# A selective-scan loop: one pass for softplus, paired Silus, a named activation table, and another split of the drives

### Which function is being tuned?

```python
xz = x @ W_in
x_m, z = jnp.split(xz, 2, axis=-1)
x_m = _silu(conv(x_m, conv_w) + conv_b)
dt_low, Bc, Cc = jnp.split(x_m @ W_x, [DT_RANK, DT_RANK + D_STATE], axis=-1)
dt = jax.nn.softplus(dt_low @ W_dt + b_dt)
dA = jnp.exp(dt[..., None] * -jnp.exp(A_log))
# scan over the 2048 tokens: s = dA * s + (dt * Bc) * x_m, for each channel and state
y = jnp.einsum('blms,bls->blm', states, Cc) + x_m * D
y = (y * _silu(z)) @ W_out
```

### Which lines change?

- Softplus: before, VectorE clamped v + b_dt into SBUF, ScalarE took Exp and Ln, TensorE made v a second time, and VectorE took the larger of v and the logarithm. Now ScalarE reads v from PSUM with Abs, takes exp(-|v|) and ln(1 + it), and VectorE adds max(v, 0) from the same PSUM bank. The bias comes in as a 65th row of the matmul.
- The Silus of u and z are made in pairs, and after them ScalarE loads the table that holds both Exp and Ln by name.
- Drives of 16 states: VectorE 8, ScalarE 4, GpSimd 4 (before 10, 6, 0).
- The steps at which pieces are issued and used move with this.

```diff
--- before.py
+++ after.py
@@ -70,9 +70,9 @@
         w_tap = sb("w_tap", [P, KC, CH])
         w_x = sb("w_x", [P, KB, R + 2 * NS])
         w_all = sb("w_all", [P, KB, P])
-        w_dt = sb("w_dt", [R, CH])
+        w_dt = sb("w_dt", [R + 1, CH])
         w_out = sb("w_out", [P, KB, DM])
-        chan = sb("chan", [P, 3, KB])
+        chan = sb("chan", [P, 2, KB])
         skip = sb("skip", [P, KB, P])
         decay_rate = sb("decay_rate", [P, KB, NS])
         pick_r = sb("pick_r", [P, NS, P], F32R)
@@ -89,6 +89,7 @@
         b_split = sb("b_split", [P, NCHUNK, CHUNK], F32R)
         low_c = sb("low_c", [P, CHUNK])
         low = low_c[0:R]
+        low_1 = low_c[0:R + 1]
         c_rows = low_c[C_AT:C_AT + NS]
         carry = sb("carry", [P, KB, NS])
         decay = sb("decay", [P, RING, CHUNK])
@@ -167,12 +168,14 @@
 
 
 
-        BY_ACT, BY_POOL = (5, 7, 9, 11, 13, 15), ()
+        BY_ACT = ((4, 7, 10, 13), (1, 5, 9, 13))
+        BY_POOL = ((6, 9, 12, 15), (3, 7, 11, 15))
         EARLY = 3
+        PAIRS_AT = (9, 12, 15, 18)
 
         def maker(n):
-            s = n % NS
-            return "act" if s in BY_ACT else "pool" if s in BY_POOL else "dve"
+            g, k, s = place(n)
+            return "act" if s in BY_ACT[k] else "pool" if s in BY_POOL[k] else "dve"
 
         def made(n, *by):
 
@@ -184,24 +187,20 @@
         def beside(g):
             last = g + 1 == CHUNKS
             out = [("turn", 0, 0, t, (0,)) for t in range(TB)] if g == 0 else []
-            out += [("v", g, 1, t, (3,)) for t in range(TB)]
+            out += [("v", g, 1, t, (1,)) for t in range(TB)]
             if g:
-                out += [("back", g - 1, 1, t, (4,)) for t in range(TB)]
-                out += [("out", g - 1, 0, t, (5 + t,)) for t in range(TB)]
-            out += [("again", g, 1, t, (7,)) for t in range(TB)]
-            out += [("turn", g, 1, t, (9,)) for t in range(TB)]
-            u_at = ((10, 10, 11, 11), (12, 12, 13, 13), (14, 14, 15, 15), (16, 17, 17, 18))
-            z_at = (11, 13, 16, 19)
-            for i in range(KB * TB):
+                out += [("back", g - 1, 1, t, (5,)) for t in range(TB)]
+                out += [("out", g - 1, 0, t, (6 + t,)) for t in range(TB)]
+            out += [("turn", g, 1, t, (8,)) for t in range(TB)]
+            for i, at in enumerate(PAIRS_AT):
                 if not last:
-                    out.append(("u", g + 1, i % KB, i // KB, u_at[i]))
-                out.append(("z", g, i // TB, i % TB, (z_at[i],)))
+                    out.append(("u", g + 1, i % KB, i // KB, (at, at, at + 1, at + 1)))
+                out.append(("z", g, i // TB, i % TB, (at + 2,)))
             out += [("back", g, 0, t, (21,)) for t in range(TB)]
             if not last:
                 out += [("mixed", g + 1, 0, t, (22 + t,) * KB) for t in range(TB)]
-                out += [("v", g + 1, 0, t, (25,)) for t in range(TB)]
-                out += [("bT", g + 1, 0, 0, (26,))]
-                out += [("again", g + 1, 0, t, (28,)) for t in range(TB)]
+                out += [("bT", g + 1, 0, 0, (25,))]
+                out += [("v", g + 1, 0, t, (26,)) for t in range(TB)]
                 out += [("turn", g + 1, 0, t, (30,)) for t in range(TB)]
             return [(kind, chunk, k, t, tuple(PERIOD * g + at for at in when))
                     for kind, chunk, k, t, when in out]
@@ -210,19 +209,33 @@
         START += [("mixed", 0, 0, t, ()) for t in range(TB)]
         START += [("bT", 0, 0, 0, ())]
         START += [("v", 0, 0, t, ()) for t in range(TB)]
-        START += [("again", 0, 0, t, ()) for t in range(TB)]
         PIECES = START + [piece for g in range(CHUNKS) for piece in beside(g)]
         FINISH = [("back", CHUNKS - 1, 1, t, ()) for t in range(TB)]
         FINISH += [("out", CHUNKS - 1, 0, t, ()) for t in range(TB)]
         PIECES += FINISH
-        SOFTEN_0, SOFTEN_1 = 25 + ACT_LATER, 3 + ACT_LATER
-        DTU_0, DTU_1 = 28 + DVE_LATER, 7 + DVE_LATER
+        SOFTEN_0, SOFTEN_1 = 26 + ACT_LATER, 1 + ACT_LATER
+        RAISE_0, RAISE_1 = 28, 3
+        DTU_0, DTU_1 = RAISE_0 + 1, RAISE_1 + 1
+
+        def taken_at(piece):
+
+            kind, g, k, t, when = piece
+            if kind == "u":
+                return when[-1] + 1 + ACT_LATER
+            return 1 if (kind, g, k) == ("turn", 0, 0) else when[-1] + ACT_LATER
+
+        def used_at(piece):
+
+            kind, g, k, t, when = piece
+            if kind == "v":
+                return when[-1] + (RAISE_1 - 1 if k else RAISE_0 - 26)
+            return when[-1] + DVE_LATER
 
         def count_of(kind, g, k, t):
 
             if kind == "bT":
                 return g + 1
-            if kind in ("v", "again", "z", "back", "turn"):
+            if kind in ("v", "z", "back", "turn"):
                 return (g * KB + k) * TB + t + 1
             return (g * TB + t) * KB + k + 1 if kind == "u" else g * TB + t + 1
 
@@ -249,12 +262,13 @@
                              x[b, c * CHUNK:(c + 1) * CHUNK].rearrange("(i p) d -> p i d", p=P)
                              ).then_inc(x_loaded[g], 16)
             for out, source in ((w_x[:], W_x.rearrange("(k p) n -> p k n", p=P)),
-                                (w_dt[:], W_dt),
+                                (w_dt[0:R], W_dt),
+                                (w_dt[R:R + 1], b_dt.rearrange("(o c) -> o c", o=1)),
                                 (w_out[:], W_out.rearrange("(k p) n -> p k n", p=P)),
                                 (decay_rate[:], A_log.rearrange("(k p) s -> p k s", p=P))):
                 sp.dma_start(out, source).then_inc(w_loaded, 16)
             with nc.allow_non_contiguous_dma(reason="a few scalars of each channel"):
-                for n, source in enumerate((conv_b, D, b_dt)):
+                for n, source in enumerate((conv_b, D)):
                     sp.dma_start(chan[:, n, :], source.rearrange("(k p) -> p k", p=P)
                                  ).then_inc(w_loaded, 16)
 
@@ -269,6 +283,8 @@
 
         @block.gpsimd
         def _(pool):
+            pool.memset(low_c[R:R + 1], 1.0).then_inc(ones_row, 1)
+            pool.wait_ge(ones_row, 1)
             pool.memset(w_all[:], 0.0).then_inc(constants, 1)
 
             pool.memset(pick, 0.0).then_inc(constants, 1)
@@ -357,7 +373,7 @@
                 elif kind == "mixed":
                     if g and t == 0:
                         act.wait_ge(c_stored, 16 * g)
-                        act.wait_ge(v_again, KB * TB * g)
+                        act.wait_ge(v_summed, KB * TB * g)
                     act.wait_ge(mixed_summed, count_of(*piece[:4]))
                     act.copy(low[:, span], bank[0:R]).then_inc(low_ready, 1)
                     act.copy(b_split[B_AT:B_AT + 32, g % 2, span], bank[B_AT:B_AT + 32]).then_inc(b_high, 1)
@@ -391,8 +407,13 @@
 
             def soften(g, k):
 
-                act.wait_ge(clamped, count_of("v", g, k, TB - 1))
-                act.activation(dt[:, k, :], dt[:, k, :], ACT.Exp).then_inc(dt_exp, 1)
+                for t in range(TB):
+                    number = PIECES.index(next(p for p in PIECES if p[:4] == ("v", g, k, t)))
+                    act.wait_ge(v_summed, count_of("v", g, k, t))
+                    act.activation(dt[:, k, t * BANK:(t + 1) * BANK], psum[:, PIECE + number % 2, :],
+                                   ACT.Abs).then_inc(dt_abs, 1)
+                act.wait_ge(dt_abs, count_of("v", g, k, TB - 1))
+                act.activation(dt[:, k, :], dt[:, k, :], ACT.Exp, scale=-1.0).then_inc(dt_exp, 1)
                 act.wait_ge(dt_exp, KB * g + k + 1)
                 act.activation(dt[:, k, :], dt[:, k, :], ACT.Ln, bias=1.0).then_inc(dt_log, 1)
 
@@ -413,6 +434,7 @@
                 if piece[:4] == ("u", 0, 0, 1):
                     take_turned(2)
                 take(piece, number)
+            act.preload_act_table_set("natural_log_exp_and_others")
             act.activation(decay_rate[:], decay_rate[:], ACT.Exp).then_inc(rate_exp, 1)
             soften(0, 0)
 
@@ -420,7 +442,7 @@
             for n in range(STEPS):
                 g, k, s = place(n)
                 if s == 0:
-                    act.wait_ge(dt_ready, count_of("again", g, k, TB - 1))
+                    act.wait_ge(dt_ready, count_of("v", g, k, TB - 1))
                 before = n - RING
                 if before >= 0:
                     act.wait_ge(scanned, before + 1)
@@ -433,9 +455,13 @@
                                scale=decay_rate[:, k, s:s + 1]).then_inc(decay_ready, 1)
                 if n >= HALF and s == TAKE_Y:
                     take_y(n // HALF - 1)
+                silu = False
                 for number, piece in enumerate(PIECES):
-                    if piece[4] and piece[4][-1] + ACT_LATER == n:
+                    if piece[4] and taken_at(piece) == n:
                         take(piece, number)
+                        silu = silu or piece[0] in ("u", "z")
+                if silu:
```

(33 more changed lines are left out.)

### What did one profiled run look like?

One profiled execution on the slowest core, in us unless ns is written; L12 is line 12 of the kernel. 1 busy time (PEld: TensorE's weight loads), 2 busy tenths in 40 slices (PEclk: granted clock), 3 DMA queues, 4 the chain that ended last, 5 costly groups with the idle time before them and its releaser, 6 DMA issues. The chain is left out here.

```text
span 998.2 us, 12259 instructions
## 1 busy us (share of the span) xinstructions
PE 699.9 (70%) x3935; PEld 492.2 (49%) x3935; DVE 651.0 (65%) x1273; ACT 534.6 (54%) x1001; POOL 520.7 (52%) x412
## 2 busy tenths in 40 slices
PE   4868987989889898788766654788705650478860
PEld 2455556755567555576554334556505420455650
DVE  6588888978989789899995786022206778602220
ACT  1479998689886898868853660132204280013220
POOL 5056667666576656768683300668640230066864
PEclk9979998889988898898896955689856885578995
DMA  4224334434344343434433413123323024012332
GB/s 129 87 102 152 130 128 148 147 127 148 133 144 136 139 146 132 143 133 163 153 128 101 145 41 91 45 32 43 35 21 90 1 55 129 2 43 33 44 35 21
DMA packets 60074, 96.11 MB, mean 96 GB/s; under 512 B 6392, under 2 KB 40224, under 8 KB 60000
## 3 DMA queue, kind: packets, MB, share of 16 engines
q1 hardware_dynamic: 48192, 85.67, 26.3%
q0 software_dynamic: 11264, 8.66, 6.7%
q10 hardware_dynamic: 560, 1.05, 0.4%
HBM read 81.99 MB, written 13.37 MB: 96 GB/s over the span
## 5 line engine op out<-in xcount | busy, mean ns | idle before, releaser
L323 POOL TENSOR_TENSOR product<-state,c_all 128x1024 f32<-128x1024 f32 x128 | 302.0, 2369 | 191.2 <-DVE state L555 176.9
L555 DVE TENSOR_TENSOR_SCAN state<-decay,m_psum 128x1024 f32<-128x1024 f32 x64 | 145.4, 2281 | 14.2 <-ACT decay L432 5.8
L555 DVE TENSOR_TENSOR_SCAN state<-decay,carry,m_psum 128x1024 f32<-128x1024 f32 x64 | 148.7, 2340 | 7.5 <-ACT decay L432 2.8
L702 PE MATMUL m_psum<-ident,product 128*128 128x128 f32 x1024 | 149.5, 293 | 3.3 <-POOL product L323 3.3
L432 ACT ACTIVATE decay<-dt,decay_rate 128x1024 f32<-128x1024 f32 x128 | 145.3, 1144 | 2.8 <-DVE state L555 2.4
L702 PEld LDWEIGHTS m_psum<-ident,product 128*128 128x128 f32 x1024 | 124.2, 151 | 33.7 <-issue 27.1
L802 POOL DMA_INDIRECT f_got<-f_table,f_tokens x64 | 62.0, 969 | 149.8 <-DVE f_tokens L1168 121.4
L389 ACT ACTIVATE drive_T<-dtu_T,b_T 128x128 f32<-128x128 f32 x384 | 121.7, 389 | 15.0 <-PE m_psum L728 13.6
L538 DVE TENSOR_TENSOR m_psum<-m_psum,dtu 128x1024 f32<-128x1024 f32 x80 | 97.3, 1216 | 26.0 <-PE m_psum L718 25.6
L1335 ACT ACTIVATE f_hidden<-f_psum,shared_b_T 128x512 f32<-128x512 f32 x64 | 43.9, 687 | 119.7 <-PE f_psum L1373 111.5
L718 PE MATMUL m_psum<-b_split,pick_r 64*128 64x512 f32 x160 | 64.1, 483 | 25.7 <-DVE state L555 25.4
(11 more groups left out here) (191 smaller groups left out, 1106.0 us busy)
## 6 DMA issues: line engine op xcount, KB each, us to landing
c_all<-c_dram SPq DMA_DIRECT2D x128, 512.0 KB, 3.7
f_table<-f_rows SPq DMA_DIRECT2D x2, 2176.0 KB, 10.6
X<-in_L_attn_a_x SPq DMA_DIRECT2D x4, 512.0 KB
f_w_raw<-in_L_ffn_fc2s SPq DMA_DIRECT2D x1, 2048.0 KB, 15.4
between<-f_f SPq DMA_DIRECT2D x1, 2048.0 KB, 8.8
X<-between SPq DMA_DIRECT2D x4, 512.0 KB
out<-f_f SPq DMA_DIRECT2D x1, 2048.0 KB, 9.7
f_got<-f_table,f_tokens POOLq DMA_INDIRECT x64
```

The source lines that it names most:

```text
L323: pool.tensor_tensor(product[:, n % RING, :], state[:, n % RING, :], c_all[:, n % RING, :], ALU.mult).then_inc(product_ready, 1)
L555: dve.tensor_tensor_scan(state[:, n % RING, :], decay[:, n % RING, :], pair(n).rearrange("p a t -> p (a t)"), 0.0 if starts_batch(g) else ...
L702: last = pe.matmul(psum[:, Y + i // BT, i % BT * P:(i % BT + 1) * P], product[:, n % RING, i * P:(i + 1) * P], ident[:], start=False, stop ...
```

### How long did it take before?

| | |
|---|---|
| median of 3 executions | 1000.58 us (999.71 to 1001.28) |
| profiled execution | 1000.11 us, span 998.2 us |
| busy in the span: PE, DVE | 699.9 us (70%), 651.0 us (65%) |
| busy in the span: ACT, POOL | 534.6 us (54%), 520.7 us (52%) |
| granted TensorE clock, mean of the span | 0.815 of full speed |

### Faster or slower?

The edit saved 1.3% of the run time.

| | before | after |
|---|---|---|
| median | 1001.35 us (999.71 to 1002.5, 8 executions) | 988.45 us (985.33 to 990.2, 7 executions) |
| ratio, 95% interval | | 0.9868 (0.9851 to 0.9885) |
| profiled execution, span | 1000.11 us, 998.2 us | 987.59 us, 985.9 us |

A forecast was written before the change was run, and what follows sets the result against it. VectorE was taken to bound the scan loop, TensorE a close second. Minus 31 us of work, minus 4 us of decay waits and plus 3 us of new waits sum to minus 32 us: 968 us, range 952 to 993 us.

The forecast's parts named there:

- VectorE sets the pace: Scan loop: VectorE, busy 425.6 of 488 us, bounds it, with TensorE a close second at 407.0 us.
- the 31 us forecast: VectorE in the scan loop: 19.5 us of multiplications and 11.9 us of clamps go, 31 us of its work.
- the subtraction of the 16 moved multiplications: VectorE's drives: 16 of 80 multiplications of 1.216 us leave it, taking 19.5 us off the loop.
- its term for waits: VectorE's waits: minus 4 us for decays, plus 3 us for GpSimd's products and the softplus result.
- VectorE's waits for decays: VectorE waiting for ScalarE's decays, 2.8 us in the row shown: should mostly vanish, counted as minus 4 us.
- GpSimd's load: GpSimd in the loop: 32 drives add 76 us and bring it to 394 us, the same as VectorE's.
- the softplus result: VectorE takes it at the step at which ScalarE makes it; part of 3 us of new waits.
- the price of a product: GpSimd's 32 drives: each costs as much as its product, 2.369 us, 76 us in all.
- The forecast danger: GpSimd's drives take twice a product: GpSimd needs 470 us, the loop 500 us, the kernel about 1012 us.
- the slower outcome: Whole kernel slower by over 0.2%, chance 0.11; strongest way there was GpSimd drives at twice a product, about 1012 us.
- 12 us of clamps: Softplus on VectorE: the 16 clamps of 0.742 us go, 11.9 us.
- 4 us of decay waits: VectorE's waits for ScalarE's decays: minus 4 us, as ScalarE ends near 320 us.

### Why was the prediction right in direction and wrong in size?

**The main cause.** The change has two parts that work against each other. One moves drives, the inputs dt * u * B of the scan, from VectorE and ScalarE to GpSimd; it is called the split. The other is the softplus, the Silus and their tables. The one-pass softplus with the paired Silus and the named table gains 20 us: with it and the old split of the drives the kernel took 982.0 us, against 1002.3 us before (ratio 0.9801, 0.9785 to 0.9818). The new split of the drives then loses about 7 us: the whole change stands at a ratio of 0.9868 (0.9851 to 0.9885). The new split alone, on the kernel before, took 1016.1 us, 14 us more than without it. The forecast had counted about 16 us of gain for each part: the first was undervalued by 4 us, and the second overvalued by about 23 us.

**What bounds the loop.** It was forecast that VectorE sets the pace and that work taken from it shortens the loop one for one. Its busy time did fall by 29.3 us, close to the 31 us forecast, but its idle time in the loop rose from 53.9 to 69.5 us. The step that failed is the subtraction of the 16 moved multiplications, 19.5 us, from the loop in full, with its term for waits: 3 us of new waits less 4 us of old ones were forecast, and they came to 15.6 us more. The old ones, VectorE's waits for decays, hardly shrank (8.6 to 7.5 us). The forecast also named the places wrongly: it looked at GpSimd's load and at the softplus result, while GpSimd was idle 85 us of the changed loop and VectorE waited 3.5 us for that result.

**Why the new split costs time with two buffers.** ScalarE's and GpSimd's drives share two buffers for the transposed drive, and a buffer comes free when TensorE has transposed what is in it. With six such drives in a half of 16 steps, ScalarE's drives waited 13.6 us for TensorE in the kernel before, and with eight in the changed kernel 60.5 us. Not all of this is the split's: with the old split and the rest of the change the wait was 36.0 us, and with the split alone 66.8 us. The number of such drives and the states that they fall on changed together and were not taken apart. ScalarE then has little lead over VectorE, and brings the copy of the summed y out of PSUM, which stands behind its drives in its order, late. TensorE stands still for this copy, with the next broadcast behind it: the fifth step of each second-block half went from 5 to 5.5 us to 9 to 10.5 us, 18 us over the four chunks. With a third buffer, and no other difference, ScalarE's wait fell to 13.0 us and the kernel took 972.0 us instead of 988.5. The fourth and fifth steps of the second-block halves together, 35.5 us over the four chunks in the kernel before and 53.1 in the changed one, took 40.2 us with it. Copying y one step earlier, ahead of the pair of Silus, only moved the wait to the step before it in three chunks of four; in the last one it took 6 us off (48.4 us over the four). So the buffer accounts for most of it, 13 of 18 us; some is left, since the fifth step still took 7.6 to 7.8 us with three buffers, against 5.2 to 5.5 us in the first three chunks with the old split.

A lower TensorE clock has a small part in this. The 16 matmuls behind the copy took 2.05 us in the first chunk, at full clock, and 2.90, 3.58 and 3.78 us in the others, in part or all at half clock; the fifth step took 8.9 us in the first chunk and 9.9 to 10.5 us in the others. From these differences I estimate the clock's share at 4 of the 18 us. Over the loop the mean granted clock is 0.89 before and after.

**Whether the split pays with enough buffers.** With three buffers the new split took 972.0 us and the old one 973.8 us, with overlapping intervals (0.9677 to 0.9709, and 0.9688 to 0.9751). VectorE did 18.1 us less work (388.7 against 406.8 us) and the loop was 0.8 us shorter, so that work came back as idle time. Most of it came back in the second-block halves: their first five steps took 19.8 us with either split in the first three chunks, although the new one has two multiplications less there, and the fifth was the longer by what the second and the fourth had saved. VectorE's multiplications waited 26.0 us for broadcasts with the new split and 15.6 us with the old one, and its scans 9.5 us against 4.8 us for transposes; TensorE was busy 382.2 against 374.8 us, and each moved drive needs eight transposes in place of two broadcasts. That 19.5 us of multiplications can be subtracted from the end was wrong here with two buffers and with three. Which wait on TensorE keeps it from paying was not tried.

**GpSimd.** The drives were forecast at the price of a product, 76 us. They took 1.924 us each, 61.6 us in all, less than a product's 2.375 us. The forecast danger, a drive of twice a product, did not come. Where the slower outcome came, with the split alone, GpSimd was busy 374 us of 487, and VectorE's longest waits were for TensorE's broadcasts (45.5 us) and ScalarE's decays (16.2 us), so GpSimd's load does not explain it.

**The softplus and the tables.** The forecast gave this part 12 us of clamps and 4 us of decay waits; it gave 20 us. The forecast undervalued ScalarE. Without naming the exp/ln table, with 16 table loads of 1.283 us more in the loop, the kernel took 992.7 us instead of 982.0: 10.7 us of time (8 us by the ratios, 0.9881 against 0.9801) for 20.5 us of work on an engine that was idle 85 us of the loop. The way is the same as above: two of the extra loads stand ahead of the copy of y in the first-block halves, and over the loop TensorE waited 20.8 us for copies of y instead of 10.6 us. The rest, 10 us (1002.9 to 992.7 us), is the one-pass softplus and the pairs together, which were not taken apart. In the kernel before, ScalarE waited 35.5 us for VectorE's clamps ahead of its Exp, and this wait no longer exists; what it was worth in time no run shows.

The Trainium skill's page "ScalarE: Activation LUTs", section "What ACT_TABLE_LOAD costs", gives about 1283 ns for a load and 1380 ns more for a drain. The trace agrees on the load. It shows no such drain: with a decay ending at 231.73 us, a load and the Silu behind it started at 231.75 and 233.05 us.

### What carries over to other kernels?

Before moving work off the busiest engine, look at what ring the moved work passes through and who frees it: at a two-deep ring the wait went from 36 to 60 us when 8 items in 16 steps passed through it instead of 6, and one more buffer gained more than twice what the move had lost. Test the parts of a composite change one by one; here one part gained 20 us and the other lost 7. Look for the single instruction for which the others stand still: here it was twice ScalarE's copy of y, once behind a full ring and once behind table loads, on an engine that was idle a fifth of the loop.

### What did the runs show of the hardware?

In the long step of the second chunk TensorE's clock fell to half, not while it stood still but after it had started again. The view of busy time in short stretches of the changed kernel; the granted clock is the third number from the right:

```profile
236.60:238.80 2.20, 0.05 (x1) 0.00 (x0) 2.06 (x1) 2.20 (x5) 1.29 (x1) 1.00 0.37 123
238.90:239.80 0.90, 0.90 (x8) 0.90 (x9) 0.19 (x1) 0.90 (x2) 0.58 (x1) 1.00 0.84 323
239.90:243.20 3.30, 3.30 (x18) 3.30 (x17) 0.00 (x0) 2.28 (x2) 3.30 (x2) 0.50 0.23 84
243.30:246.00 2.70, 2.70 (x9) 1.09 (x9) 0.15 (x1) 0.69 (x1) 0.16 (x1) 1.00 0.36 141
```

The engine was idle for 2.2 us, worked 0.9 us at full clock (2.4 GHz), then 3.3 us at a granted 0.50 (1.2 GHz), then at full clock again. A sum of eight transposing matmuls took 1.89 us there instead of 1.04 to 1.09. At the same place the kernel before had 1.9 us of idle time, and its granted clock stayed at 1.00 in the 4 us that followed. Standing still alone does not settle it: in the first chunk of the changed kernel TensorE stood still 2.3 us for the same copy, and its granted clock stayed at 1.00 in the 4 us that followed. In the last chunk, where it stood still 4.2 us, the granted clock was 1.00 for the first 3 us and 0.50 in the last one, so there it fell before TensorE started again. The Trainium skill's page "TensorE: Matmul & The Clock Gate", section "What's actually happening", names the same two levels, 1.2 and 2.4 GHz, and the trace agrees.
